# First attention of a two-layer decoder: scores taken a second time with the keys on the partitions, in place of turned probabilities

## The chip, the cores and the metric

One Trainium2 chip, 8 cores, one program on all of them without exchange between them. Four cores work on each of the two sequences. The metric is the device time of the slowest core in microseconds; the kernel before has a median of 641.5 us in 3 runs.

## The reference, cut to what matters

Six sublayers, each followed by a sum with its input and a layer norm. Only the first is touched:

```python
qkv = jnp.einsum('btc,oc->bto', x, w_attn)              # T = 512, C = 1024, 32 heads of 32
q, k = _apply_rope(q, cos, sin), _apply_rope(k, cos, sin)
scores = jnp.einsum('bhqd,bhkd->bhqk', q, k) / jnp.sqrt(hd)
attn = jax.nn.softmax(jnp.where(causal, scores, -jnp.inf), axis=-1)
y = jnp.einsum('bhqk,bhkd->bhqd', attn, v)
...
ascores = jnp.einsum('bhqd,xhkd->bhqk', q, ak) / jnp.sqrt(C)   # 10 prefix keys
y = y + jnp.einsum('bhqk,xhkd->bhqd', gating[0] * jax.nn.softmax(ascores), av)
return jnp.einsum('btc,oc->bto', y, w_proj)
```

To keep float32 accuracy on 16-bit products, every operand is split in a high and a low float16 part, and three products (high by high, high by low, low by high) are added.

## The kernel before, in words

`stage_attention0` writes one queue of instructions per engine by hand, slot by slot. A slot `s` holds a fixed share of each kind of work; 16 slots (`ROUND`) take one group of 4 heads through the projection (`project`, L279: 6 products of 384 columns a slot), while the group before is attended to. There are 8 groups, and attention runs 20 slots (`START`) behind projection. A unit is one head and one tile of 128 queries; a window is the 4 heads of a tile. The tiles come in the order 3, 0, 2, 1, so the keys of a unit are 4, 1, 3 and 2 blocks of 128 columns. `unit(s, lag)` gives the unit whose step stands in slot `s`.

Steps of a unit, each on the engine named, with the lag in slots:
- lag 0, PE `scores` (L320): for two heads at a time three products of 32 rows, into the two banks SC. DVE `biased_scores` (L521): adds the mask, writes the negated scores to probs and their row minimum to nmax.
- lag 1 (`EXP`), ACT (L476): the exponential of probs in SBUF, with the row sum through the accumulator.
- lag 3 (`TURN`), PE `turn_probs` (L330): float32 transposes of probs, block by block, into the banks PT. ACT copies them to probsT_h as float16 (L482).
- lag 4 (`LOW`), DVE: the low part from PT in PSUM less probsT_h (`split_lo`, L70).
- lag 5 (`ATTEND`), PE `attend` (L254 to L256 in `three`): probabilities by v, into the banks OB.

Around them: after each tile of projection ACT takes q and k out (L444) and v (L445), DVE makes the low part of v, and POOL applies the rotary embedding in four instructions (`rope`, L656, L660 twice, L664). Twice a round PE turns two tiles of q and k (`turn_qk`, L306), ACT copies the high part (L449), DVE makes the low part (L70, a_qkT_l). Once a round the 10 prefix keys are worked off: scores, softmax (L542, L544; ACT L488), values, transposes (L366), apT (ACT L492, DVE L70). `normalise` divides a window by its sums (L532 to L537: the last adds y and ya, both in SBUF), PE turns y (L400), ACT and DVE write yT. POOL also makes the low part of the next weights in two instructions of 768 columns, four times a round (L645, L647). ACT and DVE prepare pieces of the later weights (L462, and L70 with s<-xo and s<-xoT). SP loads weights ahead, and at the end of its queue the rows of x (L248), which the next stage adds.

Each engine takes its queue in order, so an instruction that waits holds all behind it.

## Time and profile before

| | |
|---|---|
| median of 3 runs (lowest, highest) | 641.5 us (637.91, 695.14) |
| the profiled execution | 636.98 us |
| its span on the slowest core | 635.2 us |
| spans of the 8 cores | 626.0 to 635.2 us |
| PE, DVE, ACT, POOL busy, share of the span | 86%, 71%, 53%, 43% |

The profile is of one execution on the slowest core. Times in it are counted from the start of the span. "Busy" counts the time in which an engine has an instruction under way; durations of neighbours overlap somewhat, so the distance between starts is often less than a duration. PEclk is the granted TensorE clock as a share of 2.4 GHz. "Idle before" is idle time in front of an instruction, with what ended it.

### The profile page before, as it was taken

Reading aid. Unit: us, or ns where it says so; the run is one execution under the profiler, and the core shown is the slowest. Engines: PE = TensorE matmul, PEld = TensorE weight load, DVE = VectorE, ACT = ScalarE, POOL = GpSimd, SP = SyncE. Lnnn points to the kernel's source line nnn. Section 1 sums busy time; section 2 is a strip of 40 time slices with the busy share of each in tenths; the row PEclk is TensorE's granted clock in tenths of the full one; section 3 lists DMA queues with packets and bytes.
Section 4 is the critical chain, followed back from the end, with each engine's and each line's share of the span. In section 5 each row is a group of like instructions: output and inputs, shape, how many; then the busy total and the mean of one; then the engine's idle time right before and its main releaser. Section 6 shows DMA issues by size and latency. Waiting matters only on the chain. (4 is left out here: it accounts for less than half of the span.)

```text
span 635.2 us, 13511 instructions; the slowest of 8 cores (626.0 to 635.2 us)
## 1 busy us (share of the span) xinstructions
PE 545.7 (86%) x5061; PEld 346.6 (55%) x5068; DVE 449.4 (71%) x1079; ACT 338.6 (53%) x794; POOL 270.7 (43%) x316
## 2 busy tenths in 40 slices
PE   4769999999999999997979589999997997888542
PEld 1335565666666656665544335555695675884220
DVE  3556878777868778768654888878646986785554
ACT  4446666676767676657526232222235994666030
POOL 0364647665646646131006872212235880216220
PEclk9897999999999999999979889999998999789965
DMA  8842313131231600000007235000058951659400
GB/s 221 264 151 85 118 51 90 54 108 60 74 95 28 212 39 3 2 1 3 2 2 271 67 116 232 1 2 2 0 212 313 263 210 34 233 199 178 88 1 33
DMA packets 17073, 65.33 MB, mean 103 GB/s; under 512 B 4080, under 2 KB 5488, under 8 KB 15472
## 3 DMA queue, kind: packets, MB, share of 16 engines
q1 hardware_dynamic: 16464, 61.06, 29.4%
q0 software_dynamic: 544, 3.41, 3.0%
q8 instruction: 41, 0.67, 0.4%
q14 instruction: 24, 0.20, 0.1%
HBM read 66.29 MB, written 0.52 MB: 105 GB/s over the span
## 5 line engine op out<-in xcount | busy, mean ns | idle before, releaser
L279 PE MATMUL bank<-a_w_h,xT 128*128 128x384 f16 x512 | 150.0, 338 | 14.3 <-DVE a_w_l L70 9.5
L482 ACT ACTIVATE a_probsT_h<-bank 128x512 f16<-128x512 f32 (+3 forms) x128 | 55.6, 435 | 62.5 <-PE bank L330 61.9
L279 PE MATMUL bank<-a_w_l,xT 128*128 128x384 f16 x256 | 86.7, 339 | 0.0
L279 PEld LDWEIGHTS bank<-a_w_h,xT 128*128 128x128 f16 x512 | 52.6, 103 | 47.7 <-DVE a_w_l L70 11.6
L476 ACT ACTIVATE a_probs<-a_probs,a_nmax 128x512 f32<-128x512 f32 (+3 forms) x128 | 71.8, 561 | 9.2 <-DVE a_nmax L521 9.0
L521 DVE CUSTOM_DVE_ANT_0 a_probs<-bank,a_bias 128x512 f32<-128x512 f32 (+3 forms) x128 | 57.3, 483 | 22.6 <-PE bank L320 21.2
L656 POOL TENSOR_TENSOR a_t<-a_qk,a_cos 128x256 f32<-128x256 f32 x32 | 24.3, 758 | 106.5 <-ACT a_qk L444 86.9
L70 DVE SCALAR_TENSOR_TENSOR a_probsT_l<-bank,a_probsT_h 128x512 f16<-128x512 f32 (+3 forms) x128 | 61.4, 480 | 7.4 <-ACT a_probsT_h L482 6.5
L330 PE MATMUL bank<-ident,a_probs 128*128 128x128 f32 x320 | 60.1, 286 | 1.2 <-DVE a_probsT_l L70 1.2
L330 PEld LDWEIGHTS bank<-ident,a_probs 128*128 128x128 f32 x320 | 36.3, 141 | 19.5 <-ACT a_probs L476 8.6
L254 PE MATMUL bank<-a_v_h,a_probsT_h 128*128 128x32 f16 x320 | 37.6, 178 | 5.5 <-DVE yT_l L70 5.4
L647 POOL TENSOR_TENSOR a_w_l<-a_w_st,a_w_h 128x768 f16<-128x768 f32 x24 | 40.1, 1671 | 2.0
L841 PE MATMUL bank<-de_w_h,xT 128*128 128x512 f16 x128 | 39.4, 379 | 0.0
L255 PE MATMUL bank<-a_v_l,a_probsT_h 128*128 128x32 f16 x320 | 37.0, 177 | 0.0
L256 PE MATMUL bank<-a_v_h,a_probsT_l 128*128 128x32 f16 x320 | 37.0, 177 | 0.0
L841 PE MATMUL bank<-s,yT_h 128*128 128x512 f16 x100 | 32.4, 408 | 5.2 <-DVE de_sums L1083 3.4
L254 PEld LDWEIGHTS bank<-a_v_h,a_probsT_h 128*128 128x128 f16 x320 | 29.5, 100 | 8.9 <-DVE yT_l L70 8.5
L737 POOL TENSOR_TENSOR de_rstd<-de_ve,de_half 128x1 f32<-128x1 f32 x12 | 6.6, 550 | 64.8 <-DVE de_ve L718 64.8
L279 PEld LDWEIGHTS bank<-a_w_l,xT 128*128 128x128 f16 x256 | 25.5, 100 | 10.3 <-issue 1.5
L660 POOL TENSOR_TENSOR a_t<-a_qk,a_sin 128x128 f32<-128x128 f32 x64 | 30.8, 501 | 0.0
L438 ACT ACTIVATE a_w_h<-a_w_st 128x768 f16<-128x768 f32 x32 | 26.6, 835 | 5.7 <-DMA a_w_st<-in_w_attn 5.7
L255 PEld LDWEIGHTS bank<-a_v_l,a_probsT_h 128*128 128x128 f16 x320 | 27.1, 97 | 1.3
(314 smaller groups left out, 1511.9 us busy)
## 6 DMA issues: line engine op xcount, KB each, us to landing
a_w_st<-in_w_attn SPq DMA_DIRECT2D x32, 384.0 KB, 3.5
de_p_st<-in_w_base SPq DMA_DIRECT2D x8, 512.0 KB, 4.4
s<-in_w_q SPq DMA_DIRECT2D x1, 4096.0 KB, 13.9
l_s<-in_w_xq SPq DMA_DIRECT2D x4, 1024.0 KB, 10.3
l_s<-in_w_o SPq DMA_DIRECT2D x1, 4096.0 KB, 17.2
s<-in_w_xk SPq DMA_DIRECT2D x1, 4096.0 KB, 26.4
l_s<-in_ctxT SPq DMA_DIRECT2D x1, 4096.0 KB, 15.9
l_s<-in_ctx_rows SPq DMA_DIRECT2D x1, 3072.0 KB, 11.5
```

Source lines behind the costliest of these rows:

```text
L70: return eng.scalar_tensor_tensor(out=out, in0=src, scalar=scale, in1=hi, op0=ALU.mult, op1=ALU.subtract)
L254: pe.matmul(out, lh, rh, start=start, stop=False)
L255: pe.matmul(out, lh, rl, start=False, stop=False)
L256: return pe.matmul(out, ll, rh, start=False, stop=stop)
L279: mm = pe.matmul(LIN[i % 2][:, 0:QKV], m.xT[:, i, k, int(p == 2), :], (w_l if p == 1 else w_h)[:, lg % 2, k, :], start=(n == 0), stop=(n = ...
L330: mm = pe.transpose(PT[u % 2][:, c * P:(c + 1) * P], probs[:, u % RING, c * P:(c + 1) * P], m.ident[:, :])
L476: act.activation(probs[:, u % RING, 0:n], probs[:, u % RING, 0:n], ACT.Exp, bias=nmax[:, u % RING:u % RING + 1], scale=-1.0, accum_out=tot ...
L482: act.activation(pT_h[:, u % 4, 0:n], PT[u % 2][:, 0:n], ACT.Copy).then_inc(pt_hi, 1)
L521: dve.tensor_tensor_reduce(probs[:, u % RING, 0:n], SC[u % 2][:, 0:n], bias[:, T - n:T], -1.0, BIG, ALU.add, ALU.min, nmax[:, u % RING:u % ...
L647: pool.tensor_tensor(w_l[:, lg % 2, at, :], w_st[:, at, :], w_h[:, lg % 2, at, :], ALU.subtract).then_inc(w_lo, 1)
L660: pool.tensor_tensor(o2[:, :, :, z * h:(z + 1) * h], src[:, :, :, (1 - z) * h:(2 - z) * h], sn, ALU.mult).then_inc(rope_part, 1)
L841: mm = pe.matmul(bank(n, h)[:, :], lhs(k, int(z == 2)), (rhs_l if z == 1 else rhs_h)[:, k, halves(h)], start=(i == 0), stop=(last and i == ...
```

## The change

Probabilities are no longer turned. The scores are taken a first time for the row maxima alone, and a second time as keys by queries, so that the exponential comes out the way `attend` needs it.

- q and k of a head are packed as three float16 blocks of 32 (high, high, low and high, low, high) beside each other (`r_p`), by ACT (`rope_hi`: two copies of the high part) and DVE (`rope_lo`: the low parts, two subtractions a tile). PE turns them head by head (`stack`, 16 float16 transposes to 96 rows), ACT copies the queries (`stack_queries`) and DVE the keys (`stack_keys`) to `stacks`, which lies in the memory of x. One product of 96 rows now gives the full score.
- `scores` is one product a unit, into one bank SC. `biased_scores` writes the masked scores to a tile that nobody reads (masked) and the minimum to a column of nmax.
- `turn_max`, once a window: PE turns the minima, ACT writes them as 4 further rows of the query stack (`max_rows`), against 4 rows of the key stack that select the head (written once by POOL).
- `keyed_scores`, lag 6: keys by queries, 100 rows, a block at a time, with a mask product for the diagonal block. ACT takes the exponential twice, as float16 into probsT_h and as float32 into exps; DVE subtracts (lag 7), PE attends (lag 8).
- The row sums come as a 33rd column of v (ones). `normalise` reads y's sums and the prefix part in PSUM; the prefix probabilities are divided beforehand (`prefix_weights`, DVE).
- Since x's memory holds the stacks, the rows of x are loaded once the last keyed scores are done.

The core of the diff:

```diff
-        EXP, TURN, LOW, ATTEND = 1, 3, 4, 5
-        LIN, SC, PT, OB = m.ps[0:2], m.ps[2:4], m.ps[4:6], m.ps[6:8]
+        KEYED, LOW, ATTEND = 6, 7, 8
+        LIN, SC, QT, PT, OB = m.ps[0:2], m.ps[2], m.ps[3], m.ps[4:6], m.ps[6:8]
+        HV, HVP, STACK, FULL = HD + 1, HD + 2, 3 * HD, 3 * HD + G
...
                 for t in range(TT):
+                    if t % 2 == 0:
+                        sp.wait_ge(st_ready, ROUND * (NG - 1 + t // 2))
                     sp.dma_start(m.x[:, t, :], d["x"][t * P:(t + 1) * P, :]).then_inc(x_in, 16)
...
+                def stack(lg, n):
+                    pe.wait_ge(r_lo, 2 * (TT * lg + 2 * n + 2))
+                    for z, bank in enumerate((QT, LIN[1])):
...
+                        for j in range(G):
+                            for t in range(2):
+                                src = packed(2 * n + t)[:, FIRST[z] + j * P:FIRST[z] + j * P + STACK]
+                                mm = pe.transpose(out[0:STACK, (2 * j + t) * P:(2 * j + t + 1) * P], src, ident_h[:, :])
+                        mm.then_inc(stacked, 1)
...
                 def scores(u):
                     wait(pe, biased, u)
-                    for p in range(3):
-                        for j in (u % G, u % G + 1):
...
+                    pe.matmul(SC[:, 0:n], stacks[0:STACK, g % 2, 0, u % G, rows_of(w)], stacks[0:STACK, g % 2, 1, u % G, 0:n],
+                              start=True, stop=True).then_inc(s_ready, 1)
+
+                def turn_max(w):
+                    pe.wait_ge(biased, G * (w + 1))
...
+                    pe.matmul(QT[0:FULL, 0:P], nmax[:, w % 2, :], m.ident[:, :], start=True, stop=True).then_inc(mx_ready, 1)
+
+                def keyed_scores(u):
+                    pe.wait_ge(mx_rows, w + 1)
+                    wait(pe, exp_done, u - 1)
+                    for c in range(n // P):
+                        if own:
+                            pe.matmul(PT[u % 2][:, at], mask_b[:, :], ident_b[:, :], start=True, stop=False)
+                        mm = pe.matmul(PT[u % 2][:, at], stacks[0:FULL, g % 2, 1, u % G, at], stacks[0:FULL, g % 2, 0, u % G, rows_of(w)],
+                                       start=not own, stop=True)
+                    mm.then_inc(st_ready, 1)
...
+                    if (u := unit(s, KEYED)) is not None:
+                        act.wait_ge(st_ready, u + 1)
+                        act.activation(pT_h[:, u % 4, 0:n], PT[u % 2][:, 0:n], ACT.Exp).then_inc(exp_hi, 1)
+                        act.activation(exps[:, u % RING, 0:n], PT[u % 2][:, 0:n], ACT.Exp).then_inc(exp_done, 1)
...
+                def prefix_weights(g):
+                    dve.wait_ge(as_exp, g + 1)
+                    dve.tensor_reduce(asum[:, :], parts, AX.X, ALU.add).then_inc(as_sum, 1)
...
                     if (u := unit(s, LOW)) is not None:
-                        dve.wait_ge(pt_hi, u + 1)
-                        split_lo(dve, pT_l[:, u % 4, 0:n], PT[u % 2][:, 0:n], 1.0, pT_h[:, u % 4, 0:n]).then_inc(pt_lo, 1)
+                        dve.wait_ge(exp_done, u + 1)
+                        dve.tensor_tensor(pT_l[:, u % 4, 0:n], exps[:, u % RING, 0:n], pT_h[:, u % 4, 0:n], ALU.subtract)\
+                            .then_inc(pt_lo, 1)
...
                     if (g := attending(s, PS_AT + 1)) is not None:
                         prefix_softmax(g)
                         prefix_values(g)
+                        prefix_weights(g)
```

On DVE, at the prefix softmax of a round (slots 5 and 6 of 16), before (a_anm and a_ab are the prefix scores' maxima and differences, a_probsT_l the low part of a unit, a_probs<-bank the bias subtraction of the next):

```order
L542 TENSOR_REDUCE a_anm<-bank 128x16 [waits a0_as_ready]
L544 TENSOR_TENSOR a_ab<-bank,a_anm 128x160 [waits a0_as_max]
L550 TENSOR_SCALAR a_avz_h<-bank,a_gate 40x128 [waits a0_ap_done,a0_av_turned]
L70 SCALAR_TENSOR_TENSOR a_avz_l<-bank,a_gate,a_avz_h 40x128 [waits a0_avz_hi]
L70 SCALAR_TENSOR_TENSOR a_probsT_l<-bank,a_probsT_h 128x256 [waits a0_pt_hi]
L521 ISA a_probs,a_nmax<-bank,a_bias 128x512 [waits a0_s_ready,a0_pt_ready]
```

And on DVE at the same place of the changed program:

```order
L654 TENSOR_SCALAR a_avz_h<-bank,a_gate 40x128 [waits a0_ap_done,a0_av_turned]
L70 SCALAR_TENSOR_TENSOR a_avz_l<-bank,a_gate,a_avz_h 40x128 [waits a0_avz_hi]
L637 TENSOR_REDUCE a_asum<-a_aprobs 128x16 [waits a0_as_exp]
L639 RECIPROCAL a_arc<-a_asum 128x16 [waits a0_as_sum]
L641 TENSOR_TENSOR a_aprobs<-a_aprobs,a_arc 128x160 [waits a0_as_rec]
L622 TENSOR_TENSOR a_r_p<-a_r,a_r_p 128x4x32 [waits a0_r_hi]
L623 TENSOR_TENSOR a_r_p<-a_r,a_r_p 128x4x32
L713 TENSOR_TENSOR a_probsT_l<-a_exps,a_probsT_h 128x384 [waits a0_exp_done]
L602 ISA a_masked,a_nmax<-bank,a_bias 128x512 [waits a0_s_ready,a0_biased]
```

Five instructions came in between the prefix values and the next low part, three of them behind a wait for ACT's prefix exponentials, two behind ACT's high part of the rotated tile; the low part reads two SBUF tiles instead of a bank.

On DVE at the first turn of q and k and the split of a weight piece (slots 10 and 11), before:

```order
L70 SCALAR_TENSOR_TENSOR s<-xo,s 128x1024 [waits a0_p_hi]
L70 SCALAR_TENSOR_TENSOR a_probsT_l<-bank,a_probsT_h 128x512 [waits a0_pt_hi]
L70 SCALAR_TENSOR_TENSOR a_qkT_l<-bank,a_qkT_h 128x2x256 [waits a0_qkt_hi]
L70 SCALAR_TENSOR_TENSOR a_probsT_l<-bank,a_probsT_h 128x128 [waits a0_pt_hi]
L521 ISA a_probs,a_nmax<-bank,a_bias 128x384 [waits a0_s_ready,a0_pt_ready]
```

And of the changed program, at the same place of DVE's queue:

```order
L602 ISA a_masked,a_nmax<-bank,a_bias 128x128 [waits a0_s_ready,a0_biased]
L602 ISA a_nmax 128x1
L630 COPY x<-bank 96x4x256 [waits a0_st_ready,a0_stacked]
L70 SCALAR_TENSOR_TENSOR s<-xo,s 128x1024 [waits a0_p_hi]
L713 TENSOR_TENSOR a_probsT_l<-a_exps,a_probsT_h 128x512 [waits a0_exp_done]
L602 ISA a_masked,a_nmax<-bank,a_bias 128x128 [waits a0_s_ready,a0_biased]
```

The copy of the turned keys (to the memory of x, hence its name) now stands ahead of the split of the piece, in the slot of the transposes, and not one slot and a low part later.

## Rows read from the trace of the kernel before

**Rows 1.** Stretches of the first attention: length, busy us of each engine, granted clock, DMA
```profile
core 0: us, PE busy (x) PEld busy (x) DVE busy (x) ACT busy (x) POOL busy (x), PEclk, DMA share, GB/s
154.97:189.82 34.85, 33.75 (x380) 21.88 (x378) 27.25 (x83) 24.49 (x70) 20.83 (x28) 1.00 0.26 77
...
259.59:292.14 32.55, 29.94 (x356) 19.79 (x354) 23.72 (x81) 19.84 (x64) 10.13 (x20) 1.00 0.01 2
292.14:325.50 33.36, 30.32 (x335) 19.37 (x334) 23.86 (x87) 19.47 (x60) 0.00 (x0) 0.99 0.01 2
```

**Rows 2.** Instructions in order of time: start us, duration us, engine, line
```profile
150.52 0.23 PE L254 MATMUL bank<-a_avz_h,a_apT_h 40*128 40x128 f16 x1
...
150.58 0.22 PE L255 MATMUL bank<-a_avz_l,a_apT_h 40*128 40x128 f16 x1
...
151.93 0.60 PE L306 MATMUL bank<-ident,a_r 128*128 128x128 f32 x4
...
152.81 0.32 PE L279 MATMUL bank<-a_w_h,xT 128*128 128x384 f16 x1
...
152.97 0.32 PE L279 MATMUL bank<-a_w_l,xT 128*128 128x384 f16 x1
...
154.17 0.38 PE L320 MATMUL bank<-a_qkT_l,a_qkT_h 32*128 32x512 f16 x2
...
154.38 0.38 PE L320 MATMUL bank<-a_qkT_h,a_qkT_l 32*128 32x512 f16 x2
```

**Rows 3.** Who waited for whom, 154.97 to 189.82: us, times, longest
```profile
DVE a_apT_l L70 <- ACT a_apT_h L492: 1.8, 1, 1.8
DVE a_qkT_l L70 <- ACT a_qkT_h L449: 1.6, 1, 1.6
```

**Rows 4.** Groups of DVE by shape, 154.97 to 189.82: count, busy us, mean ns, idle before
```profile
L537 DVE TENSOR_TENSOR a_y<-a_y,a_ya 128x128 f32<-128x128 f32 x4 | 2.5, 631 | 0.1
L70 DVE SCALAR_TENSOR_TENSOR a_probsT_l<-bank,a_probsT_h 128x384 f16<-128x384 f32 x4 | 2.2, 548 | 0.5 <-ACT a_probsT_h L482 0.5
...
L70 DVE SCALAR_TENSOR_TENSOR a_qkT_l<-bank,a_qkT_h 128x512 f16<-128x512 f32 x2 | 1.4, 682 | 1.6 <-ACT a_qkT_h L449 1.6
...
L70 DVE SCALAR_TENSOR_TENSOR s<-xoT,s 128x1024 f16<-128x1024 f32 x1 | 1.2, 1220 | 0.0
```

**Rows 5.** Line L537, 292 to 326: duration ns min/median/max
```profile
L537 DVE TENSOR_TENSOR a_y<-a_y,a_ya x6: 291/292/293, 294.7 to 324.9; 128x128 f32<-128x128 f32 x6
```

**Rows 6.** Instructions in order of time, POOL against DVE
```profile
169.01 1.64 POOL L647 TENSOR_TENSOR a_w_l<-a_w_st,a_w_h 128x768 f16<-128x768 f32 x1
...
169.18 2.56 DVE L70 SCALAR_TENSOR_TENSOR s<-xo,s 128x1024 f16<-128x1024 f32 x1
...
170.62 1.80 POOL L645 TENSOR_SCALAR a_w_st<-a_w_st 128x768 f32<-128x768 f32 x1
```

**Rows 7.** Groups of POOL by shape, 154.97 to 189.82
```profile
L647 POOL TENSOR_TENSOR a_w_l<-a_w_st,a_w_h 128x768 f16<-128x768 f32 x4 | 6.6, 1645 | 0.3
L645 POOL TENSOR_SCALAR a_w_st<-a_w_st 128x768 f32<-128x768 f32 x4 | 4.4, 1094 | 0.4 <-ACT a_w_h L438 0.4
L660 POOL TENSOR_TENSOR a_t<-a_qk,a_sin 128x128 f32<-128x128 f32 x8 | 3.5, 458 | 0.0
L656 POOL TENSOR_TENSOR a_t<-a_qk,a_cos 128x256 f32<-128x256 f32 x4 | 2.9, 728 | 9.7 <-ACT a_qk L444 9.7
L664 POOL TENSOR_TENSOR a_r<-a_t 128x256 f32<-128x256 f32 x4 | 2.9, 725 | 0.3
```

**Rows 8.** Groups of ACT by shape, 154.97 to 189.82
```profile
L476 ACT ACTIVATION_READ_ACCUMULATOR a_probs<-a_probs,a_nmax 128x1 f32 x16 | 3.2, 199 | 0.0
...
L476 ACT ACTIVATE a_probs<-a_probs,a_nmax 128x384 f32<-128x384 f32 x4 | 2.5, 614 | 0.2 <-DVE a_nmax L521 0.2
...
L482 ACT ACTIVATE a_probsT_h<-bank 128x384 f16<-128x384 f32 x4 | 2.0, 491 | 2.6 <-PE bank L330 2.6
...
L488 ACT ACTIVATE a_aprobs<-a_ab 128x160 f32<-128x160 f32 x1 | 0.3, 328 | 0.0
```

**Rows 9.** Who SP waited for, whole span
```profile
SPq L207 <- DMA x<-in_x: 8.5, 1, 8.5
```

More of the change, by code:

```diff
@@ L197, in attending, with stacked_by, turned_by @@
             return g if s % ROUND == at and 0 <= g < NG else None
+        def stacked_by(s):
+            return sum(ROUND * lg + at < s for lg in range(NG) for at in QK_AT)
+        def turned_by(s):
+            return sum(START + G * (w + 1) < s for w in range(WINS))
         def finished(s):
@@ L490, in _ @@
                         act.wait_ge(at_ready, g + 1)
[L491 to L492 removed]
+                        wait(act, ap_done, TT * (g - 1))
+                        act.activation(apT_h[:, g % 2, :, :], LIN[0][0:GP, :].rearrange("p (w n) -> p w n", w=TT), ACT.Copy)\
                             .then_inc(at_hi, 1)
[L494 removed]
+                    if j == 2 and (w := window(s, 3)) is not None:
                         act.wait_ge(yt_ready, w + 1)
[L496 to L497 removed]
+                        act.activation(m.yT_h[:, w // TT, rows_of(w)], OB[w % 2][:, YT], ACT.Copy).then_inc(yt_hi, 1)
+                    for part in finished(s - 2):
+                        rope_hi(*part)
+                    for part in qk_part(s):
+                        stack_queries(*part)
                     if at in w_at(s) and s // ROUND + 1 < NG:
@@ L529, in normalise @@
+                    out = y[:, i, :].rearrange("p (g n) -> p g n", g=G)
+                    sums = OB[i][:, Y].rearrange("p (g n) -> p g n", g=G)
                     dve.wait_ge(av_done, G * (w + 1))
-                    dve.wait_ge(ap_done, w + 1)
-                    wait(dve, yt_ready, w - 1)
-                    dve.reciprocal(rc[:, i, :, :], tot[:, w % (2 * TT), :, :]).then_inc(o_step, 1)
-                    dve.wait_ge(o_step, base + 1)
-                    dve.tensor_tensor(four(y[:, i, :]), four(OB[i][:, Y]), over(0), ALU.mult).then_inc(o_step, 1)
@@ L535, in normalise @@
-                    dve.tensor_tensor(four(ya[:, :]), four(OB[i][:, YP]), over(1), ALU.mult).then_inc(o_step, 1)
-                    dve.wait_ge(o_step, base + 3)
-                    dve.tensor_tensor(y[:, i, :], y[:, i, :], ya[:, :], ALU.add).then_inc(y_done, 1)
+                    wait(dve, yt_ready, w - 1)
+                    dve.reciprocal(rc[:, i, :], sums[:, :, HD]).then_inc(o_step, 1)
+                    dve.wait_ge(o_step, base + 1)
+                    dve.tensor_tensor(out, sums[:, :, 0:HD], rc[:, i, :].unsqueeze(2).broadcast_to([P, G, HD]), ALU.mult)\
+                        .then_inc(o_step, 1)
@@ new lines, in stack_keys @@
+                def stack_keys(lg, n):
+                    dve.wait_ge(stacked, 4 * lg + 2 * n + 2)
+                    if n == 0:
+                        wait(dve, st_ready, ROUND * (lg - 1))
+                    dve.tensor_copy(stacks[0:STACK, lg % 2, 1, :, n * 2 * P:(n + 1) * 2 * P],
+                                    LIN[1][0:STACK, :].bitcast(F16).rearrange("p (g t) -> p g t", g=G)).then_inc(k_stacked, 1)
+                def prefix_weights(g):
+                    dve.wait_ge(as_exp, g + 1)
+                    parts = aprobs[:, :, :].rearrange("p w (g n) -> p (w g) n", n=NPRE)
+                    dve.tensor_reduce(asum[:, :], parts, AX.X, ALU.add).then_inc(as_sum, 1)
+                    dve.wait_ge(as_sum, g + 1)
+                    dve.reciprocal(arc[:, :], asum[:, :]).then_inc(as_rec, 1)
+                    dve.wait_ge(as_rec, g + 1)
+                    dve.tensor_tensor(parts, parts, arc[:, :].unsqueeze(2).broadcast_to([P, TT * G, NPRE]), ALU.mult).then_inc(as_done, 1)
@@ L669, in prefix_parts @@
[L669 to L670 removed]
                     pool.wait_ge(z_sum, lg + 1)
+                    wait(pool, ak_done, lg)
+                    pool.tensor_scalar(ak[:, :], akv[:, 0, :], 1 / WS, 0.0, ALU.mult, ALU.add).then_inc(ak_step, 1)
+                    wait(pool, aks_ready, lg - 1)
@@ L682, in _ @@
                 pool.wait_ge(const_in, 16 * 7)
+                for y in range(2):
+                    pool.tensor_scalar(stacks[STACK:FULL, y, 1, :, :], m.ident[STACK:FULL, STACK:FULL].unsqueeze(2).broadcast_to([G, G, T]),
+                                       WS, 0.0, ALU.mult, ALU.add).then_inc(selected, 1)
+                    pool.wait_ge(selected, y + 1)
                 for s in range(SLOTS):
```

274 lines of the change are left out of this document (154 added, 120 removed).

## The prediction

> **What bounds the kernel now.** I read the stretches first, cut at the first bias subtraction of each head group [rows 1]. A full round of the first attention takes 34.85 us: 33.75 of it PE is shown busy, DVE 27.25, ACT 24.49, POOL 20.83. Rounds of this kind run from 50 to 259.6 us, six of them; then comes one with nothing left for POOL's weight split (32.55 us), and one without projection, with its tail (33.36 us). Only these eight rounds and what lies around them are touched.
>
> PE's 33.75 flatters it, since ends are modelled; what counts is the distance between starts [rows 2]: 0.16 us for a projection product of 384 columns, 0.21 for a pair of score products of 512 columns (two heads beside each other), some 0.11 to 0.13 for a float32 transpose (four in 0.60), 0.06 for a 16-bit product of 128 columns; a wide product costs 0.42 ns a column (0.16 / 384). A round has 96 projection products (15.6), the scores of 16 units, 40 blocks in all (40 x 0.08 = 3.2), 40 transposes of probabilities (5.0), the attend products of 40 blocks (about 2.9, untouched), 8 turns of q and k (0.9) and about 3.6 of prefix and y work: 31.2 us. So PE has work for 90% of the round, and 3.6 us are gaps that neighbours make. DVE has 7.6 us idle, and the list of waits tells what two of its stalls are: 1.8 and 1.6 us for ACT [rows 3].
>
> DVE's own rows hold the clue to the change [rows 4]. The addition of y and ya, both operands in SBUF, takes 0.631 us in this round. The same instruction takes 0.292 where POOL does nothing [rows 5]. In order of time one sees why [rows 6]: DVE's split of 1024 columns is issued at 169.18 while POOL runs a 1.64 us instruction, and takes 2.56 us instead of the 1.220 of its twin [rows 4]; POOL's next instruction, issued at 170.62, takes 1.80 and ends only 0.87 after DVE does. Each holds the other off for a whole instruction. The low part of the probabilities, 16 times a round, has escaped this so far: it reads the transposes in PSUM, and its row is flat (0.548 for 384 columns).
>
> **The change on DVE.** Working from 27.25 us of busy time a round, with about 0.08 us of every duration lying beside the next instruction:
> - y is now added from PSUM, and ya's product goes: 4 x (0.63 - 0.29) and 4 x (0.29 - 0.08), together -2.2.
> - The low part reads exps and probsT_h, both in SBUF. Undisturbed that costs 0.01 more each (+0.2), and on top a wait W, 16 times.
> - rope_lo is new: 8 subtractions of 128 columns, 0.21 each, +1.7, and 8 W.
> - stack_keys for the low part of q and k, twice: 1024 16-bit columns against 512 float32 ones (0.682). Two packed a step it is no change, one a step +0.54 each. I take +0.5 (bounds 0 and +1.1).
> - the reciprocal, product and copy for the prefix: +0.6, and one W.
>
> W for an instruction that comes at a random time is the sum of POOL's squared durations over twice the round. From [rows 7]: 4 x 1.645^2 + 4 x 1.094^2 + 8 x 0.458^2 + 4 x 0.728^2 + 4 x 0.725^2 = 21.5, so 10.8 us^2 over the round: 0.31 us in one of 34.85, 0.27 in one of 39.5. It is bounded by 0 (all luck) and 0.34 (what y's addition pays). Sum: 28.05 + 25 W = 34.8 us, bounds 28.05 and 36.6. DVE, which had room, has as much work as the old round is long.
>
> That POOL and DVE lock each other out is shown above. The Trainium skill, "SBUF — State Buffer", section "SBUF: two separate sides", states it as a rule: the port pair they share is an exclusive lock for the length of an instruction, taken on DVE's side by instructions with two SBUF inputs. By that rule all 25 instructions are exposed; by the flat rows of today's PSUM form alone W would be 0 and the sum 28. The trace agrees with the rule, with 0.631 against 0.292.
>
> **What DVE will wait for.** It takes its queue in order, and three new waits stand in it. (1) prefix_weights stands in the slot before the one in which ACT makes the prefix exponentials. DVE then waits for PE's next slot (scores, keyed scores, about 0.7 us after its start), two exponentials (0.7) and the prefix one (0.33) [rows 8]: some 0.7 us idle, then 1.1 for the three instructions and 1.0 for rope_lo. Queued behind are the next low part and the next bias subtraction, and since SC is now one bank, PE's scores of the slot after that wait for it: I see PE standing 2 to 3 us once a round. (2) rope_lo waits for ACT's rope_hi, which is behind two exponentials of the same slot: about 0.4 four times. (3) stack_keys waits for PE's 16 transposes at the end of the slot, 1.5 us in one of the two places, about nothing in the other; today's place costs 1.6. The wait at apT_l (1.8 today [rows 3]) becomes shorter, about 0.9. Together 4.7 us idle, so the round is 34.8 + 4.7 = 39.5 us, +4.65. The one split of 2.56 us stands behind stack_keys and lands on the same path.
>
> **PE and ACT.** PE loses 5.0 of transposes, and 3.2 of scores become 40 x 0.054 = 2.2. It gains 40 keyed blocks and 16 mask products (56 x 0.056 = 3.1), 4 turns of maxima (0.9, float32 by four passes over 128 columns, bounded by 0.11 each), 64 short transposes for 8 long ones (3.6 - 0.9) and the prefix stacks (0.4): 31.2 + 1.1 = 32.3. It isn't relieved at all. ACT sheds the accumulator read of 0.199, 16 times, and trades 0.614 + 0.491 for two exponentials out of PSUM [rows 8]. No row has such a one; between the copy's 0.491 and the exponential's 0.614 a unit saves 0.08 to 0.32, 1.3 to 5.1 a round. It adds rope_hi (4 x 0.72), wider query stacks (+0.9) and the rows of maxima (4 x 0.59): +6.2. So 25.6 to 29.4 us, under DVE either way.
>
> The Trainium skill, "VectorE: DVE Perf Modes", section "The TRN2 errata — SBUF-src ops pay a fixed extra latency per instruction", gives ScalarE 52 cycles less for a PSUM source, which speaks for the copy's end. The trace has 0.614 against 0.491, though for two functions. The sum doesn't hang on it.
>
> **Around the rounds.** Six full rounds: 6 x 4.65 = +27.9. The seventh has only rope on POOL (W about 0.09): +1.5. The eighth gains about 1 from shorter chains, but attend comes 8 slots behind the scores instead of 5, some 4 us of thin slots at the end: +3. x now serves as the stacks, so its rows are loaded again only when the last keyed scores are done; today they land behind other work, and 4 of them took 8.5 us [rows 9]. Two of them against about 5 us of tail: +2. Prologue (more transposes, the first prefix weights, constants on DVE): +2. Sum +36.4. Against the profiled execution of 637.0 us (span 635.2) that is 673; its median of runs is 641.5, whose lower two runs lie around that execution, so I stay with 673 and let the range take the difference.
>
> **The rivals.**
> - *DVE's new load is hidden, PE stays the bound.* DVE has 7.6 us idle today; if the low parts fall into POOL's pauses, 28 to 32 us of work fit, and with PE's 32.3 and 2.6 left of today's 3.6 of gaps the round is 34.9. What is left is tail, x and prologue: about 642, no change. For it: POOL is idle 40% of a round. Against: the mean of y's additions is twice the undisturbed one [rows 4, 5], and the new waits stand in DVE's queue anyway. 15%.
> - *Faster: PE's gaps close.* The transposes and their answer (exponential, PE, copy) go out of the chain, so PE need not wait for ACT's probabilities; with W near 0 a round comes to PE's 32.3 without a gap. Six times -2.55, the seventh -0.7, tail, x and start +5: 626. It decides for this if DVE's work a round stays under 30 and its idle at the prefix under 1. For it: keyed scores follow the maxima by 2 slots, a slack that today's chain hasn't. Against: one SC bank, which ties every slot of PE to DVE. 6%.
> - *Every wait in DVE's queue counts in full.* Walking the 16 slots one by one, taking for each the later of PE and DVE, I get 42.4 us instead of 39.5, because long slots (prefix, turn and split) don't lend to short ones. Six times 7.5 plus 9: 691. PE would then stand for over 2 us twice a round, and may be granted 1.2 GHz in places where today's clock column shows 1.00 [rows 1]. 17%.
> - *The forecast,* 673: 62%, its own range 655 to 690.
>
> **How the numbers follow.** A measurement of this kernel can tell 2%, 13 us. The forecast and the third rival are slower by more, but for the low end of the forecast (0.04); the first rival is mostly within 2%, the second faster by more. Slower 0.75, same 0.19, faster 0.06. Reaching from the forecast's range up to the third rival and down to the first, I leave out about 0.1 at either end: 641 to 697.
>
> **What would show it.** In the profile after: the low part (tensor_tensor out of exps) averaging over 0.65 us at 384 columns in the six rounds and 0.56 in the last, where POOL rests; DVE over 85% busy and PE with idle stretches released by DVE's maxima or biased scores; a stall of DVE at asum; rounds of 38 to 41 us by the first bias subtraction of each group; POOL's instructions longer than today. Wrong would be: low parts at 0.56 throughout, rounds of 35 us or less, or ACT as the engine that the others wait for.

## The result, and the profile after

The changed kernel takes 697.1 us (median of 4 runs, 695.7 to 698.6) against 641.4 before: a ratio of 1.089, 95% interval 1.084 to 1.094. It is slower by 9%, and the time lies just beyond the upper end of the range (697.0). The profiled execution took 698.57 us, its slowest core (3) spans 696.8. In some executions of either kernel the cores of one die show a lower granted clock and the time is some per cent longer; ratios and intervals here compare executions without that.

Four places that both kernels have (the start of the first prefix softmax, of the last, the last low part of yT, and the next stage's first sum on VectorE) cut every core's span into five pieces. This is the median of the eight cores, in us:

```
                        prologue   seven rounds   to last yT   to next stage   rest
before                    51.6        241.3          31.2           3.0        304.0
after                     60.3        277.3          37.9           5.2        308.9
difference                +8.7        +36.0          +6.7          +2.2         +4.9
forecast                  +2          +29.4          +3            +2            0
```

(29.4 is the forecast's 27.9 for six rounds and 1.5 for the seventh; measured, the six went from 209.2 to 242.9, +33.7, and the seventh from 31.9 to 34.5.) The medians of the pieces add up to 58.5 us, the two medians of runs are 55.7 apart. The core that ended last took 282.3 us for its seven rounds, the others 275 to 283.

Stretches of the kernel after, core 3, cut at the prefix softmax, in the columns of [rows 1]:

```profile
178.52:219.69 41.17, 33.73 (x407) 23.74 (x406) 32.10 (x91) 26.08 (x63) 22.41 (x28) 0.96 0.23 65
...
302.36:340.10 37.74, 33.53 (x382) 23.65 (x380) 24.68 (x88) 21.39 (x55) 8.42 (x16) 0.86 0.01 2
340.10:376.00 35.90, 30.32 (x329) 19.28 (x329) 22.95 (x82) 20.20 (x55) 0.00 (x0) 0.86 0.14 42
```

The first line is a full round, 41.17 us long where it was 34.85 (the second to the sixth round of all cores: 40.2 to 42.7). The second is the seventh round, the third the eighth, without projection. PE is shown as busy as before (33.73), so the 6.3 us are time in which it stood. DVE is busy for 32.10 and idle for 9.1. The groups of DVE by shape in that round, answering [rows 4]:

```profile
L713 DVE TENSOR_TENSOR a_probsT_l<-a_exps,a_probsT_h 128x512 f16<-128x512 f32 x4 | 4.4, 1100 | 0.0
L713 DVE TENSOR_TENSOR a_probsT_l<-a_exps,a_probsT_h 128x384 f16<-128x384 f32 x4 | 3.5, 876 | 0.0
...
L622 DVE TENSOR_TENSOR a_r_p<-a_r,a_r_p 128x128 f16<-128x128 f32 x4 | 2.5, 624 | 3.5 <-ACT a_r_p L512 3.5
...
L641 DVE TENSOR_TENSOR a_aprobs<-a_aprobs,a_arc 128x160 f32<-128x160 f32 x1 | 1.4, 1378 | 0.0
L630 DVE COPY x<-bank 96x1024 f16<-96x1024 f16 x2 | 1.4, 688 | 1.3 <-PE bank L339 1.3
...
L617 DVE TENSOR_TENSOR a_y<-a_y,bank 128x128 f32<-128x128 f32 x4 | 1.2, 290 | 0.4
```

The same lines from 300 to 372 us, where POOL rests, as [rows 5] for the old kernel:

```profile
L713 DVE TENSOR_TENSOR a_probsT_l<-a_exps,a_probsT_h 128x384 f16<-128x384 f32 x10 | 5.5, 552 | 1.7 <-ACT a_exps L556 1.7
...
L622 DVE TENSOR_TENSOR a_r_p<-a_r,a_r_p 128x128 f16<-128x128 f32 x4 | 1.2, 290 | 2.4 <-ACT a_r_p L512 2.4
L641 DVE TENSOR_TENSOR a_aprobs<-a_aprobs,a_arc 128x160 f32<-128x160 f32 x2 | 0.6, 324 | 0.1
```

The difference between the two fences is what POOL costs DVE: 0.32 a low part at 384 columns, 0.33 at L622, 1.05 at L641. Over all groups it comes to 5.4 us, and to 5.8 of the 32.1 if the low parts are held against the same subtraction out of PSUM in e1 (0.413 at 256 columns, 0.282 at 128). The y addition, which reads PSUM now, is at 0.290 and escapes. In order of time, POOL against DVE (as [rows 6]):

```profile
195.30 1.13 POOL L759 TENSOR_SCALAR a_w_st<-a_w_st 128x768 f32<-128x768 f32 x1 [2.93 <-ACT a_w_h L496]
195.65 1.32 DVE L713 TENSOR_TENSOR a_probsT_l<-a_exps,a_probsT_h 128x512 f16<-128x512 f32 x1
196.52 1.95 POOL L761 TENSOR_TENSOR a_w_l<-a_w_st,a_w_h 128x768 f16<-128x768 f32 x1
...
197.23 0.34 PE L350 MATMUL bank<-x 96*128 96x384 f16 x1 [1.89 <-DVE a_nmax L602]
197.31 1.71 DVE L713 TENSOR_TENSOR a_probsT_l<-a_exps,a_probsT_h 128x512 f16<-128x512 f32 x1
```

A low part that takes 0.685 alone takes 1.32, the bias subtraction behind it starts at 196.89, and PE's next scores, which need the one SC bank, stand 1.89 us. Who waited for whom from 178.5 to 218 us, as [rows 3]:

```profile
PE bank L350 <- DVE a_nmax L602: 4.0, 3, 1.9
...
DVE a_r_p L622 <- ACT a_r_p L512: 3.5, 3, 1.5
...
DVE a_masked L602 <- PE bank L350: 1.9, 4, 0.7
PE bank L419 <- DVE a_aprobs L641: 1.7, 1, 1.7
...
DVE x L630 <- PE bank L339: 1.3, 2, 0.6
...
DVE a_asum L637 <- ACT a_aprobs L562: 1.1, 1, 1.1
...
DVE a_apT_l L70 <- ACT a_apT_h L566: 0.5, 1, 0.5
```

PE stands 5.7 us for DVE (lines 1 and 4 of this list), and DVE 8.3 for ACT and PE: they hold each other in turn. That DVE waits for PE's scores is not new. The same list of the kernel before, 154.97 to 189.82, has

```profile
DVE a_probs L521 <- PE bank L320: 2.2, 3, 1.0
```

which [rows 3] leaves out. POOL and ACT by shape in the same round, as [rows 7, 8]:

```profile
L761 POOL TENSOR_TENSOR a_w_l<-a_w_st,a_w_h 128x768 f16<-128x768 f32 x4 | 7.3, 1816 | 0.3
...
L759 POOL TENSOR_SCALAR a_w_st<-a_w_st 128x768 f32<-128x768 f32 x4 | 3.6, 910 | 8.0 <-ACT a_w_h L496 8.0
```

```profile
L556 ACT ACTIVATE a_exps<-bank 128x384 f32<-128x384 f32 x5 | 2.4, 487 | 0.0
...
L554 ACT ACTIVATE a_probsT_h<-bank 128x384 f16<-128x384 f32 x4 | 1.9, 487 | 3.0 <-PE bank L373 3.0
```

PE behind two stands, by windows of 1 us and then in order of time; [rows 2] has 0.16 us from one 384-column product to the next, here it is 0.32 from 186.08 to 186.40:

```profile
184.00:185.00 1.00, 0.56 (x11) 0.50 (x12) 0.72 (x3) 0.00 (x0) 0.00 (x0) 1.00 0.70 212
185.00:186.00 1.00, 1.00 (x14) 0.56 (x10) 0.70 (x2) 0.96 (x3) 0.00 (x0) 0.67 0.30 117
186.00:187.00 1.00, 1.00 (x5) 0.57 (x4) 0.80 (x2) 0.94 (x3) 0.00 (x0) 0.50 0.03 8
187.00:188.00 1.00, 1.00 (x13) 0.89 (x13) 0.96 (x6) 0.64 (x3) 0.58 (x1) 0.50 0.00 0
```

```profile
182.95 0.62 PE L419 MATMUL bank<-ident,a_aprobs 128*40 128x128 f32 x4 [1.73 <-DVE a_aprobs L641]
...
184.44 0.39 PE L350 MATMUL bank<-x 96*128 96x512 f16 x1 [0.87 <-DVE a_nmax L602]
...
186.08 0.52 PE L306 MATMUL bank<-a_w_l,xT 128*128 128x384 f16 x1
186.40 0.52 PE L306 MATMUL bank<-a_w_h,xT 128*128 128x384 f16 x1
```

Half of the full clock, 1.2 GHz, is granted for some 3 us. Last, the load of x, for whose end SP waits; in [rows 9] it is L207:

```profile
SPq L229 <- DMA x<-in_x: 4.7, 1, 4.7
```

### The profile page after: what moved, and what is told of

Its sections match the earlier page's. It is cut to its first block and busy times, and to the rows that moved or that the text cites. A ratio compares the mean times of both kernels' runs of the same rounds, so it can differ in the third digit from the quotient of the medians.

```text
span 696.8 us, 14122 instructions; the slowest of 8 cores (682.3 to 696.8 us)
## 1 busy us (share of the span) xinstructions
PE 562.1 (81%) x5292; PEld 368.2 (53%) x5292; DVE 481.0 (69%) x1145; ACT 353.6 (51%) x730; POOL 281.0 (40%) x318
## 5 line engine op out<-in xcount | busy, mean ns | idle before, releaser
L713 DVE TENSOR_TENSOR a_probsT_l<-a_exps,a_probsT_h 128x512 f16<-128x512 f32 (+3 forms) x128 | 80.4, 629 | 3.8 <-ACT a_exps L556 3.6
L306 PEld LDWEIGHTS bank<-a_w_h,xT 128*128 128x128 f16 x512 | 53.4, 104 | 55.4 <-issue 15.4
L602 DVE CUSTOM_DVE_ANT_0 a_masked<-bank,a_bias 128x512 f32<-128x512 f32 (+3 forms) x128 | 62.0, 485 | 28.7 <-PE bank L350 26.5
L350 PE MATMUL bank<-x 96*128 96x512 f16 (+3 forms) x128 | 40.3, 315 | 24.9 <-DVE a_nmax L602 24.4
L556 ACT ACTIVATE a_exps<-bank 128x512 f32<-128x512 f32 (+3 forms) x128 | 55.6, 434 | 0.0
L373 PE MATMUL bank<-x 100*128 100x128 f16 x320 | 47.3, 228 | 0.2
L759 POOL TENSOR_SCALAR a_w_st<-a_w_st 128x768 f32<-128x768 f32 x24 | 22.2, 926 | 45.4 <-ACT a_w_h L496 45.4
L279 PE MATMUL bank<-a_v_h,a_probsT_h 128*128 128x33 f16 x320 | 38.6, 182 | 1.4 <-DVE yT_l L70 1.2
L281 PE MATMUL bank<-a_v_h,a_probsT_l 128*128 128x33 f16 x320 | 37.6, 179 | 0.0
L280 PE MATMUL bank<-a_v_l,a_probsT_h 128*128 128x33 f16 x320 | 37.6, 179 | 0.0
L622 DVE TENSOR_TENSOR a_r_p<-a_r,a_r_p 128x128 f16<-128x128 f32 x32 | 13.0, 407 | 30.3 <-ACT a_r_p L512 30.3
L373 PEld LDWEIGHTS bank<-x 100*128 100x128 f16 x320 | 30.4, 102 | 6.0 <-issue 0.6
## 6 DMA issues: line engine op xcount, KB each, us to landing
s<-in_w_xk SPq DMA_DIRECT2D x1, 4096.0 KB, 29.4
l_s<-in_ctxT SPq DMA_DIRECT2D x1, 4096.0 KB, 15.4
```

The source lines that it names most:

```text
L279: pe.matmul(out, lh, rh, start=start, stop=False)
L280: pe.matmul(out, lh, rl, start=False, stop=False)
L281: return pe.matmul(out, ll, rh, start=False, stop=stop)
L306: mm = pe.matmul(LIN[i % 2][:, 0:QKV], m.xT[:, i, k, int(p == 2), :], (w_l if p == 1 else w_h)[:, lg % 2, k, :], start=(n == 0), stop=(n = ...
L350: pe.matmul(SC[:, 0:n], stacks[0:STACK, g % 2, 0, u % G, rows_of(w)], stacks[0:STACK, g % 2, 1, u % G, 0:n], start=True, stop=True).then_i ...
L373: mm = pe.matmul(PT[u % 2][:, at], stacks[0:FULL, g % 2, 1, u % G, at], stacks[0:FULL, g % 2, 0, u % G, rows_of(w)], start=not own, stop=True)
```

## The experiments

Two theories stood at the start. *Locks*: DVE's new instructions with both operands in SBUF and POOL's wide ones shut each other out. *Queue order*: prefix_weights stands in DVE's queue one slot before ScalarE makes what it needs, so DVE, and behind it PE, stands once a round. A third came from the clock rows: *the half clock* costs by itself. For each run the seven rounds are given (median of the eight cores, 277.3 us in the changed kernel, 241.3 before), since they repeat better than a whole run: on a chip where the kernel before took 654.1 us instead of 641.4, e6, e7 and e8 still gave 276.6 to 278.4. The six rounds without the seventh are named where the two differ. Ratios are against runs of the kernel before on the same chip.

**e1, the low part reads PSUM.** The second exponential is written back over its scores (and the waits that guard the bank change with it, not shown).

```
-  act.activation(exps[:, u % RING, 0:n], PT[u % 2][:, 0:n], ACT.Exp)
+  act.activation(PT[u % 2][:, 0:n], PT[u % 2][:, 0:n], ACT.Exp)
-  dve.tensor_tensor(pT_l[..], exps[:, u % RING, 0:n], pT_h[..], ALU.subtract)
+  dve.tensor_tensor(pT_l[..], PT[u % 2][:, 0:n], pT_h[..], ALU.subtract)
```

> The second exponential is written back into its PSUM bank instead of exps in SBUF, so DVE's low part again has one SBUF and one PSUM input; the bank is held until DVE has read it. Theory 1 (DVE and POOL lock each other out at instructions with two SBUF inputs): the low part's mean at 384 columns falls from 0.876 us to about 0.55, DVE's busy time a round by the 3.4 us that the 16 low parts pay, and the kernel by 2 to 3.4 us in each of six rounds: 12 to 20 us off, ratio to before 1.058 to 1.070. Theory 2 (the order of the queues alone makes the time: prefix weights, stack copies, one bank of scores): the low parts get shorter but the idle time grows by as much, 0 to 4 us off.

Ratio 1.065 (1.057 to 1.073), seven rounds 265.2 us: 12.1 of the 36.0 are gone. The group of DVE in one round of e1:

```profile
L713 DVE TENSOR_TENSOR a_probsT_l<-bank,a_probsT_h 128x384 f16<-128x384 f32 x4 | 2.2, 545 | 0.0
```

It is flat, 0.545 for 0.876. The locks on the low part are a third of the rounds' loss. Behind the rounds some of it comes back: to the last yT takes 40.8 us, where the changed kernel has 37.9.

**e2, the prefix exponential a slot earlier.** `attending(s, PS_AT + 2)` on ScalarE becomes `attending(s, PS_AT + 1)`.

> ACT takes the prefix exponential one slot earlier (slot 5, behind its two exponentials), so that DVE's prefix_weights in slot 5 does not wait for ACT's slot 6. Theory 2: DVE's 1.1 us of idle before asum goes, PE's gap of 1.73 + 0.87 us at slots 6 and 7 shrinks to under 1.5 and with it perhaps the half clock behind it (about 1.6 us): 1 to 3 us a round over 7 rounds, 7 to 20 us off. Theory 1 alone: only the idle microsecond, 0 to 7 us off, and the product L641 still pays 1 us to POOL.

Ratio 1.062 (1.057 to 1.067), seven rounds 266.5: 10.8 us gone. In a round of e2 neither DVE at asum nor PE at the transposes of the prefix weights appears among the waits (1.1 and 1.7 us in the changed kernel). The queue order is real too and about as large. It isn't free of locks, though: moved, the division L641 falls into a pause of POOL and takes 0.324 us for 1.378 in all six rounds. DVE's busy time a round stays at 32.2, so other instructions pay in its place.

**e3 and e4, POOL's weight split reduced to one column**, in the changed kernel and, as a control, in the one before.

```
-  pool.tensor_scalar(w_st[:, at, :], w_st[:, at, :], WS, 0.0, ..)
-  pool.tensor_tensor(w_l[.., at, :], w_st[:, at, :], w_h[.., at, :], ..)
+  pool.tensor_scalar(w_l[.., at, 0:1], w_st[:, at, 0:1], WS, 0.0, ..)
```

> POOL's two wide instructions for the low part of the weights shrink to one column (the low part of the weights is left out, from the third group on). Theory 1: nearly all waits of the 25 exposed DVE instructions go (5.8 us a round by the trace), low part at 384 columns 0.55 us in all rounds; with less clock loss behind shorter gaps 25 to 40 us off. Theory 2: under 10 us off.

> The same left out of the kernel before, as the control: only four y additions (0.35 us each) and one split of 1024 columns (1.3 us) are exposed there. Theory 1: 0 to 2.5 us a round, 0 to 15 us off, well under what e3 gives. If the weights on POOL held something else up (their arrival for the projection), both kernels gain the same.

e3: ratio 1.038 (1.032 to 1.045), seven rounds 249.9, so 27.4 of the 36.0 us are gone. e4: ratio 0.999 (0.995 to 1.003), seven rounds 240.9 against 241.3. POOL's eight wide instructions cost the new kernel 5% and the old one nothing, though the old one's y additions were locked as well [rows 4, 5]. One round of e3:

```profile
167.80:203.95 36.15, 32.07 (x407) 23.07 (x406) 27.02 (x91) 25.79 (x63) 12.54 (x24) 1.00 0.27 74
```

DVE's busy time is 27.0 us, 5.1 less. It is not yet undisturbed, since rope stays on POOL: the low part at 384 columns is at 0.682. The clock is full without anything having been done for it.

DVE is busy for 27.0 us here and for 27.3 in a round of the old kernel, so its load alone doesn't tell why the old one bore its locks. The new one has only one bank for the scores, which ties each scores product to DVE's last subtraction. No run gave it two, so that part of the reason is argued and not shown.

**e5, e1 and e2 together.**

> Both edits at once: the low part reads the second exponential back from PSUM, and the prefix exponential runs one slot earlier. Alone they gave ratios of 1.0646 and 1.0616 against 1.0888 for the change. Theory A (the lock waits and the queue order at prefix_weights are two separate costs): the gains add, ratio 1.037 (1.030 to 1.044), about 665 us, rounds of 36.5 to 37.5 us. Theory B (both only let VectorE catch up at the same place, where PE stands for the probabilities' transposes): the second adds little, ratio 1.055 to 1.062, rounds of 38.5 us.

Seven rounds 250.1 us: 27.2 gone, where 12.1 + 10.8 = 22.9 would be the sum. Full rounds take 36.0 us, nearer to theory A (36.5 to 37.5) than to B (38.5). The medians of the runs, 679.6 and 654.1, make 1.039, without an interval; it decides nothing, since the kernel before took 12.7 us more on that chip than on the first (see e14). By the rounds the gains add, with a little more than the sum.

**e6 and e7, the two parts that the change's own words name.** e6 sets KEYED from 6 to 5; e7 puts rope_hi ahead of the slot's exponentials.

> The keyed scores one slot earlier (KEYED 5 for 6; low part and second product stay). The change's own few words name this slot as a part of it. Theory A (PE and VectorE stand for prefix_weights and for locks, not for the keyed scores): no difference, ratio 1.085 to 1.092. Theory B (the slot matters: sooner it meets the wait for the row maxima and PE stands for them once a window, 16 times 0.3 to 1 us a round... four windows a round, so 1 to 3 us): slower, ratio 1.10 to 1.12. Theory C (later exponentials are what delays the low part): faster, 1.075.

> ScalarE does rope_hi ahead of the two exponentials of its slot instead of behind them, the other part that the change's few words name. Theory A (ScalarE is about 60% busy and rope_lo's wait of 3.5 us in six rounds is small): ratio within 0.005 of 1.0888. Theory B (VectorE stands for rope_hi 4 times a round at about 0.9 us and that is on the path): 2 to 3 us less a round, ratio 1.065. Theory C (the exponentials come 0.6 us later four times a round, and with them the low part): slower, ratio 1.095 to 1.10.

Seven rounds 276.6 and 278.1, ratios 1.078 (1.062 to 1.095) and 1.079 (1.065 to 1.093). Neither matters for the rounds, a difference of under 1 us to the changed kernel. In e7 DVE waits 2.3 us a round for rope_hi instead of 3.5 and nothing comes of it, so that wait was not what set the end. The whole-run intervals are too wide here to say more.

**e9, PE kept busy.** Unread products of 128 columns in four places of each round where PE stands.

```
+  for _ in range(n):
+      pe.matmul(LIN[1][:, QKV:QKV + P], xT[..], xT[..], ..)
```

> The change, with extra products of 128 columns put into a free part of a PSUM bank where PE stands: 24 ahead of the transposes of the prefix probabilities, 18 ahead of the prefix projection, 12 at the start of slot 7 and 28 behind a wait in slot 12 of each round; none of them is read. They fill PE's gaps and do no work that counts. Theory A (the half clock that the records show behind such gaps is a cost of its own, on top of the wait): the granted clock of a round goes from 0.96 to 0.99 or 1.00 and the seven rounds from 277 us (median of the cores) to 265 to 272. Theory B (PE waits for VectorE anyway, and a full clock only makes it wait longer): 277 to 282 us, since the extra products take about 5 us of PE a round, partly beside its waits.

Stretch 140 to 300 us of core 3, first of the changed kernel, then of e9:

```profile
140.00:300.00 160.00, 132.81 (x1561) 93.07 (x1560) 124.05 (x351) 100.96 (x239) 84.37 (x109) 0.94 0.17 48
```

```profile
140.00:300.00 160.00, 144.89 (x1910) 109.55 (x1907) 125.31 (x355) 101.76 (x244) 86.53 (x110) 1.00 0.17 49
```

The clock went from 0.94 to 1.00, the seven rounds from 277.3 to 280.7, the ratio is 1.084 (1.078 to 1.090). The six full rounds take 241.0 us for 242.9. So the full clock, with 12 us more of products in the stretch shown, gives back 1.9 of their 33.7: where PE waits for VectorE, the half clock is mostly a mark that PE has been standing. Theory B. What grew is the seventh round, 39.0 for 34.5: PE stands less there, the added products are in the way, and seven cores are granted only 0.87 to 0.91 (the one at 1.00 takes 36.8).

Outside the six rounds the half clock does cost. The seventh round of the changed kernel on core 0, against 37.74 us at 0.86 on core 3 (second line of the first list under the result), and the eighth behind it:

```profile
301.94:336.39 34.45, 29.41 (x381) 21.13 (x380) 24.55 (x88) 21.28 (x55) 8.42 (x16) 1.00 0.01 2
336.39:374.30 37.91, 31.12 (x329) 19.94 (x330) 23.40 (x83) 20.39 (x56) 0.00 (x0) 0.83 0.16 46
```

The work is the same, and PE's waits for DVE are not longer on core 3 (3.4 us for 4.3), so the 3.3 us go with the clock.

**e8 and e13, the prologue.** e8 puts POOL's two selector instructions (1.9 us each; the expectation took 3.9 for one of them, which is both) behind the first two ropes; e13 also moves DVE's casts of the new constants to slot 6.

> GpSimd writes the selector rows of the stacks (two instructions of 3.9 us each) behind its first and second rope instead of ahead of them. Theory A (they delay the first rope by 3.0 us and VectorE's casts of the weights by lock waits in the prologue, and that is on the path of the 5.3 us that the prologue grew by): 2 to 4 us less, ratio 1.083 to 1.086, the first prefix softmax at 54 to 56 us instead of 57.84. Theory B (the path of the prologue runs over VectorE's own constants and over rope_hi and rope_lo): less than 1 us, ratio 1.088.

> VectorE's casts of the new constants (identity in two types, selector columns, mask) go from ahead of its first part of the values into slot 6, behind it, and GpSimd's selector rows behind its first two rope instructions as in e8. Theory A (the prologue's 8.7 us are these instructions in front of what PE's third row tile waits for: it began at 26.24 us instead of 24.94): the first prefix softmax at 56 to 57.5 us (median of the cores) instead of 60.3. Theory B (they are the longer serial chain behind the rope: row copy on ScalarE, two subtractions on VectorE, stacking on PE, a 1024-wide copy, and then the stacked prefix keys, each behind the other): 59 to 60.5 us.

The first prefix softmax starts at 60.4 and 60.5 us (60.3 in the changed kernel), ratios 1.084 (1.074 to 1.094) and 1.088 (1.078 to 1.097). Neither set is on the path: e13 brings PE's third row tile on core 3 from 26.24 to 23.26 us, and it is lost again. The trace shows where. ScalarE's queue of the changed kernel, core 3:

```profile
44.43 1.24 ACT L536 ACTIVATE xo<-xo,q_zp,q_inv 128x1024 f32<-128x1024 f32 x1 [4.24 <-DMA xo<-in_ctx_rows]
45.58 0.36 ACT L502 ACTIVATE a_qk<-bank 128x256 f32<-128x256 f32 x1
...
49.30 0.63 ACT L512 ACTIVATE a_r_p<-a_r 128x512 f16<-128x512 f32 x1 [3.19 <-POOL a_r L778]
```

The evacuation of the fourth row tile (L502) stands behind a quantisation piece that waits for its DMA. In e13 it does so too and starts at 45.90, where the 3 us won are gone. In the kernel before the same pair starts at 41.84 and 42.99 on that core:

```profile
41.84 1.24 ACT L459 ACTIVATE xo<-xo,q_zp,q_inv 128x1024 f32<-128x1024 f32 x1 [5.72 <-DMA xo<-in_ctx_rows]
42.99 0.36 ACT L444 ACTIVATE a_qk<-bank 128x256 f32<-128x256 f32 x1
```

That is 2.6 us on this core, and the longer chain from the evacuation to the prefix softmax (45.58 to 57.84, before 42.99 to 53.20) another 2.0, with the row copy, two subtractions and the stacked prefix keys in it. This division is read from the two traces of one core, and no run varied it. On this core the prologue grew by 4.6 us; what makes it 8.7 on the median core is not divided.

**e10, half of x not loaded again.**

> Two of the four row tiles of x are not loaded again behind the stage; GpSimd sets them to zero instead, so the rows that this part adds to the output are missing. Theory A (the load of x in 4 transfers, 25 us beside the weights' traffic, ends last and holds the next stage for 3.7 us where before it was 1.2 us): the part from the last prefix softmax to the end goes from 351.5 us (median of the cores) to 348.5 to 349.5. Theory B (the next stage waits for the last rows of y as before, and x only looks late): 351 to 352.

From the last low part of yT to the next stage's first sum: 3.1 us, against 5.2 in the changed kernel and 3.0 before. The load of x is on the path, and half of it costs 2.1 us. Only this piece tells: the part from the last prefix softmax to the end went from 351.5 to 347.4, ratio 1.082 (1.077 to 1.087), but e13, which loads all of x, has 346.7 there. And e9, which loads all of it too, has 3.7 in the piece, so the cost isn't the same in every version.

**e12, e5 and e3 together.**

> Both edits of e5 and, as in e3, GpSimd's low part of the weights cut to one column (left out of the computation). Theory A (each of the three takes its own piece until PE's own work of 33.5 to 34 us a round is the bound): seven rounds 243 to 246 us, the kernel's 241 or a little over; ratio 1.015 to 1.03, what is left being the prologue's 8 us and the end of the stage. Theory B (e3 and e5 removed the same delay): 249 to 250 us, ratio 1.038.

Seven rounds 245.8, ratio 1.034 (1.030 to 1.037). From 277.3, e3 takes 27.4, e5 takes 27.2, both together 31.5. So they remove largely the same delay, VectorE being late, from its two sides. Together they remove all of it from the six full rounds: 209.8 us, against 209.2 in the kernel before and 242.9 in the changed one. What is left of the seven is in the seventh, 36.0 for 31.9, at a clock of 0.90 to 0.95. The seven rounds came out where theory A had them, the whole ratio above it. One full round of e12 on core 1:

```profile
165.13:200.40 35.27, 32.01 (x407) 23.17 (x406) 26.04 (x93) 27.72 (x63) 10.84 (x24) 1.00 0.28 76
```

**e11 and e14, the attempts at a fast version.** e11 is e5, with e8, and with POOL's scaling of the weights given to ScalarE (from the third group on); e14 is e5 and e13.

> A version meant to be fast: both edits of e5 (low part read from PSUM, prefix exponential a slot earlier), selector rows behind the first rope, and GpSimd's scaling of the weights (910 ns, four a round) given to ScalarE, so that GpSimd only subtracts (1.8 us, four a round). Theory A (the locks that are left come from GpSimd's wide instructions, both kinds alike): seven rounds from 250 us to about 246 to 248, ratio 1.03. Theory B (only the two-operand subtraction matters, and ScalarE's in-place work delays its exponentials): 250 us or more, ratio 1.04.

> The fastest version that computes everything: both edits of e5 and e13's. Theory A: prologue 56 to 57.5 us, seven rounds 250 us, ratio 1.033. Theory B: prologue 60, seven rounds 250, ratio 1.038 as e5; no version beats the kernel before either way.

e11: seven rounds 258.4, ratio 1.055 (1.048 to 1.062), worse than e5, as its theory B had it: four more 768-column instructions in ScalarE's queue cost more than four fewer on POOL give. In the round of the slowest core DVE's low part now waits 1.7 us for ScalarE, where e5 shows no such wait. e14: prologue 60.3, rounds 250.5, ratio 1.056 (1.045 to 1.066). The rounds are as e5's, and so are the runs: medians of 677.1 and 679.6 us. The ratio is higher than the forecast 1.038 because the forecast was e5's, taken against 654.1, while the kernel before takes 643.0 here. So 1.056 stands for the two edits, where the change has 1.089. No version reaches the kernel before.

## Why the prediction missed

It had the sign, the stage and the main cause right, locks and the order of VectorE's queue, and was 24 us too low. Its sum was +36.4, and the pieces measured +58.5. Of the 22.1 that are missing, the prologue has 6.7, the seven rounds 6.6, the untouched rest 4.9, the end of the stage 3.7 and x 0.2. The two steps that failed are the price of the prologue, set by a count of instructions, and DVE's waits, each taken as if PE were ready. By its own steps:

- **W and DVE's work.** Forecast 34.8 us a round with 6.75 of lock waits (25 x 0.27); measured 32.1 with 5.8, so its own work was 26.3 for 28.05. The lock was real, and e1, e3 and e4 show what it is worth. stack_keys was free (0.688 against 0.682, the lower bound), the split of xo went back to 1.21.
- **What DVE waits for: the term that was mis-sized inside the rounds.** Forecast 4.7 us, measured 9.1. The three waits named are there: asum 1.1 (0.7 forecast), stacks 1.3 (1.5), apT 0.5 (0.9). rope_hi took 3.5 instead of 1.6. Wholly missing were 1.9 us at the bias subtraction: DVE waiting for PE's scores, which wait for DVE. The old trace had this wait already, at 2.2 us. I had counted DVE's waits as if PE were always ready. Nor do they count one for one: e7 took 1.2 us off the longest and nothing came of it, e2 took 1.1 off at asum (and the lock off L641) and gave 1.7 a round. The two errors partly cancel (32.1 + 9.1 = 41.2 for 39.5). The six rounds grew by 33.7 instead of 27.9, the seventh by 2.5 instead of 1.5.
- **The prologue: the step that failed most.** Forecast +2, measured +8.7. It was put at a round number from the count of new instructions; e8 and e13 show that these are not what sets it. In its place core 3 shows 2.6 us by which a quantisation piece that waits for its DMA holds ScalarE's evacuation later, and 2.0 of a longer chain behind it; the rest of the 8.7 is open.
- **Eighth round and tail.** +6.7 for +3. Attend comes three slots later than before, which was in the forecast; what the forecast lacks is the clock, 0.83 to 0.89 in this stretch where the kernel before has 0.97. Over cores and versions its length goes with the clock: 36.8 us at 0.89, 37.9 at 0.83, 40.1 to 41.0 at 0.80 and 0.81 (e1, e12). No run varied the clock here by itself, so how much of the 3.7 it has stays open.
- **x.** +2 against +2.2, and e10 bears the mechanism out.
- **The untouched rest.** Forecast 0, in this execution +4.9. In e1 to e5 and e9 to e14 the same piece is 303.4 to 306.9, against 304.0 and (e4) 303.4 for the kernel before, so the change accounts for 3 us at most; the remainder of the 4.9 is open.
- **PE and ACT.** PE "isn't relieved at all": e12, with DVE out of the way on two sides, still needs 35.3 us for a full round. ACT: an exponential out of PSUM costs 0.487, no more than the old copy's 0.491, and its busy time of 26.1 lies in the 25.6 to 29.4.
- **The signs to look for.** The low part over 0.65 and 0.56 at the end (0.876, 0.552), the stall at asum, rounds of 38 to 41 us (37.8 to 42.5 on core 3): seen. DVE over 85% busy: not seen, it was 78%. POOL's instructions longer: the subtraction is (1.816 for 1.645), the scaling is shorter (0.910 for 1.094). Of the signs against it, one was there in part: DVE waits 5.1 us a round for ACT. But e7 shows that most of this, the wait for rope_hi, set nothing.
- **The rivals.** The third, every wait in full with 691, was nearest, but by luck: it had +45 in the six rounds, where +33.7 was measured and the forecast's +27.9 is closer, and +9 for all the rest, where 25 came. Its lower clock appeared (0.50 in places); e9 gave 1.9 us back for it in the six rounds. The first, DVE's load hidden with rounds of 34.9, is what the six rounds of e12 came to (35.0 on average).
- **Slips in the working.** In [rows 6] POOL's instruction ends 0.68 us after DVE's, not 0.87 (170.62 + 1.80 against 169.18 + 2.56), and 96 products at 0.16 are 15.4 us, not 15.6. Neither moves the sum.

On the rules named in the prediction: the port pair's exclusive lock (the Trainium skill, "SBUF — State Buffer", "SBUF: two separate sides") agrees with 0.876 against 0.552 at the same shape. The rule on ScalarE's PSUM source (the Trainium skill, "VectorE: DVE Perf Modes", "The TRN2 errata — SBUF-src ops pay a fixed extra latency per instruction") points the right way, 0.487 against the old 0.614 from SBUF. It doesn't account for the size: 52 cycles at the 1.2 GHz of that table are 0.043 us, an estimate from that page of the Trainium skill, where 0.127 was measured, and the old instruction also summed its row.

## What to carry to other kernels

Before an operand is moved from PSUM to SBUF on VectorE, look at what GpSimd does at that time: the same subtraction cost 0.55 or 0.88 us. Locks that cost the kernel before nothing cost its successor 5%, though VectorE's own work was no longer, so ask also which bank or buffer ties the next engine to it. When two engines hold each other in turn, follow their waits as a loop and do not add them one by one: of two waits of about 1.1 us a round, the removal of one, with a lock beside it, gave 1.7 us, and that of the other nothing. A low clock had its price here where VectorE didn't set the time: little in the six rounds, 3.3 us in the seventh on the core that had it. And give the prologue and the tail their own chain of starts from the trace; with +8.7 and +6.7 they were over a quarter of the loss, and a guess by count of instructions put them at a third of that.
